# Front stage of a two-layer model: the routing weights are turned later and in another PSUM bank, the mixing product behind the next turn's first scores

## The chip, the cores and the metric

The kernel runs on one core of a Trainium2 chip. The core has five engines with a queue of their own each: TensorE (PE in the rows, PEld its weight loads), VectorE (DVE), ScalarE (ACT), GpSimd (POOL) and SyncE (SP), which here only issues the DMA transfers. Each engine takes its instructions in the order in which they were written, and waits for others at semaphores. The metric is device time of one execution in microseconds (us).

## What is computed

The reference is a two-layer model on 16 sequences of 512 tokens, width 128. The change is in the first layer alone:

```
x = x + linear_attention(layernorm(x))        # chunks, 8 heads, state carried over
x = x + moe(layernorm(x))                     # 16 experts, 4 used, plus a shared one

# linear attention
o = o / max(|q . cumsum(k)|, 1);  o = rmsnorm(o);  return o @ Wo        # "mixing"
# moe
scores = sigmoid(x @ gate.T);  cw = 2.5 * (top-4 weights inside the top-2 groups, normed)
y = sum_e cw[e] * (silu(x @ Wg[e]) * (x @ Wu[e])) @ Wd[e]  +  shared expert
return x + y
```

The second layer (a gated delta rule and a second mixture of experts) is computed by later stages, which the change doesn't touch.

## The kernel before

`front_phase` computes the whole first layer. It is written as one program for each engine, and all five walk through the same turns, `for i in range(-1, NSEQ + 2)`. Turn i works on four sequences at once, in a pipeline: `now` is sequence i (its attention), `then` is sequence i+1 (its layernorm, queries, keys, values), `past` is sequence i-1 (its routing), `main` is sequence i-2 (its experts). There are 16 sequences, so most turns hold all four.

The order on each engine is written out by hand, and semaphores tie them. The parts that matter here stand at the end of a turn:

- **TensorE** (`block.tensor`): `keys_values(c)`, four products into the bank `ok` that ScalarE copies out one after the other (`take_kv`); `down(c)`, four groups of nine products, which sum the experts' output in the bank `gp`, the last raising `y_sum`; the transposes of `cw` (the routing weights, L515 before), which wait for VectorE (`cw_ready`); the transposes of `on` (the normed attention output, L526), which wait for `on_ready`; the mixing product with `wo` (L533), which waits for ScalarE's copy `oT` and raises `mixed`. The next turn begins with `scores(0)` (L402) and `expert(0)` (L385, L387). The transposes of `cw`, those of `on` and the mixing product all go to one bank, `turned`.
- **VectorE**: the routing ranks the experts and ends with `cw` (L642); two operations make `on` (L702, L704); then it waits for `y_sum` and writes `xo` (L710), the finished sequence i-2; then it waits for `mixed` and writes `x1` (L714), the residual of sequence i. The next turn's first mask (L558) and statistics (L583) follow, later the statistics of a sequence that SP has loaded (`a_st<-a_xt`, L583).
- **ScalarE** copies `cwT` (L353) and `oT` (L357) out of `turned`.
- **SP** issues, in this order in each turn: the store of `cwT` to a scratch in HBM, `cw_rows` (L218); the store of the finished sequence from `xo` (L221), after `x_used`, which L710 raises; two loads that spread `cw_rows` over the partitions as `cws` (L227, 1 MB each); the load of the sequence after the next into `xt` (L197), after `x1_ready`.
- **GpSimd** multiplies the experts' activations by `cws` (L266, `weigh`), and does the powers of the norms.

Of the kernel before, what the change touches and what calls it, by code (L numbers as in the profile page):

```python
# [7 lines left out]
ACT = mybir.ActivationFunctionType  # L8
AX_X = mybir.AxisListType.X

P = 128
# [47 lines left out]
def front_phase(nc, x_in, x_out, cw_rows, wq_t, wk_t, wv_t, wo_t, norm_w, gate_t, gate_bias, wg_t, wu_t, wd_t,  # L59
# [4 lines left out]
    NC = SEQ // P  # L64
    VW = HP
    E, NG, K, TG, SCALE = 16, 4, 4, 2, 2.5
# [5 lines left out]
    with ExitStack() as ctx:  # L72
        def sb(name, shape):
            return ctx.enter_context(nc.sbuf_tensor("a_" + name, shape, F32))
        sem = semaphores(nc, ctx, "a")
# [98 lines left out]
        def have(p, n):  # L174
            return not isinstance(p, int) or 0 <= n < NSEQ
# [112 lines left out]
        @block.scalar  # L288
        def _(act):
            act.wait_ge(sem("parity"), 1)  # L290

            def iteration(p, q):
                i = 2 * p + q
                n, k, m = q, q - 1, q - 2

                def silu(b):
                    act.wait_ge(sem("gate_sum"), (NB + 1) * (i - 2) + b + 1)
                    if have(p, m - 1) or b >= 2:
                        act.wait_ge(sem("paired"), (NB + 1) * (i - 2) + b - 1)
                    act.activation(sil[:, b % 2, :], gp[:, :], ACT.Silu).then_inc(sem("silu"), 1)  # L300

                def silus(*blocks):
                    if have(p, m):
                        for b in blocks:
                            silu(b)

                def take_o(c):
                    if have(p, n):
                        act.wait_ge(sem("o_sum"), NC * i + c + 1)
                        act.activation(os[:, c, :, :], ok[:, 0:2 * P].rearrange("p (a t) -> p a t", a=2), ACT.Copy)\  # L310
                           .then_inc(sem("o_taken"), 1)

                silus(0)
                take_o(0)
                silus(1)
                if have(p, k):
                    act.wait_ge(sem("b_turned"), i)
                    act.activation(bhT[:, k % 2, :], turned[:, :], ACT.Copy).then_inc(sem("b_hT"), 1)
                silus(2)
                if have(p, k):  # L320
                    act.wait_ge(sem("logits"), i)
                    act.activation(ex[:, :, :], turned[:, 0:NC * E].rearrange("p (c e) -> p c e", e=E), ACT.Exp, scale=-1.0)\
                       .then_inc(sem("ex_ready"), 1)
                take_o(1)
                silus(3, 4)
                take_o(2)
                silus(5, 6)
                take_o(3)
                silus(7)
                if have(p, n + 1):  # L330
                    act.wait_ge(sem("h_turned"), i + 2)
                    act.activation(hT[:, :], turned[:, :], ACT.Copy).then_inc(sem("hT_ready"), 1)
                silus(8)
                if have(p, n + 1):
                    act.wait_ge(sem("qk_sum"), i + 2)
                    for a in range(2):
                        act.activation(qT[:, a, :], sc[:, 0, :], ACT.Identity, scale=parity[:, a:a + 1])
                    act.activation(kT[:, :], sc[:, 1, :], ACT.Copy).then_inc(sem("qkT_ready"), 1)

                def take_kv(c):  # L340
                    if have(p, n + 1):
                        act.wait_ge(sem("kv_sum"), NC * (i + 1) + c + 1)
                        act.activation(kt[:, c, :], ok[:, 0:P], ACT.Copy)
                        act.activation(v1[:, c, :, 0:HD], ok[:, P:2 * P].rearrange("p (h e) -> p h e", e=HD), ACT.Copy)\
                           .then_inc(sem("kv_taken"), 1)

                take_kv(0)
                take_kv(1)
                take_kv(2)
                if have(p, k):  # L350
                    act.wait_ge(sem("cw_turned"), i)
                    wait(act, sem("cw_stored"), 16 * (i - 1))
                    act.activation(cwT[:, :], turned[0:E, :], ACT.Copy).then_inc(sem("cwT_ready"), 1)  # L353
                take_kv(3)
                if have(p, n):
                    act.wait_ge(sem("o_turned"), i + 1)
                    act.activation(oT[:, :], turned[:, :], ACT.Copy).then_inc(sem("oT_ready"), 1)  # L357

            steps(act, iteration)

        @block.tensor
        def _(pe):
            def hold(s, value):
                if not isinstance(value, int) or value > 0:
                    pe.wait_ge(s, value)
                    pe.sem_inc(sem("passed"))
# [5 lines left out]
            def iteration(p, q):  # L372
# [4 lines left out]
                def expert(b):  # L377
                    if not main:
                        return
                    if b == 0:  # L380
                        hold(sem("b_hT"), i - 1)
                        hold(sem("x_used"), i - 2)
                    else:
                        hold(sem("silu"), (NB + 1) * (i - 2) + b)
                    pe.matmul(gp[:, :], wg[:, b, :], bhT[:, m % 2, :], start=True, stop=True).then_inc(sem("gate_sum"), 1)  # L385
                    hold(sem("paired"), (NB + 1) * (i - 2) + b)
                    pe.matmul(up[:, :], wu[:, b, :], bhT[:, m % 2, :], start=True, stop=True).then_inc(sem("up_sum"), 1)  # L387

                def scores(c):
                    if not now:  # L390
                        return
                    here = slice(c * P, (c + 1) * P)
                    if c == 0:
                        hold(sem("qkT_ready"), i + 1)
                        hold(sem("o_used"), i)
                    else:
                        hold(sem("probs"), NC * i + c)
                        hold(sem("state_ready"), CARRIED * i + c)
                    for a in range(2):
                        for j in range(G):  # L400
                            rows = slice(HP * j, HP * j + HP)
                            last = pe.matmul(sc[:, j, a * P:(a + 1) * P], kT[rows, here], qT[rows, a, here],  # L402
                                             start=True, stop=True)
                    last.then_inc(sem("scores"), 1)
                    if c == 0:
                        hold(sem("kv_taken"), NC * i + NC)
                    else:
                        hold(sem("o_taken"), NC * i + c)
                        for a in range(2):
                            for j in range(G):  # L410
                                rows = slice(HP * j, HP * j + HP)
                                pe.matmul(ok[rows, a * P:(a + 1) * P], state[rows, a, :], qT[rows, a, here],
                                          start=(a == 0), stop=False, skip_group_check=True)
# [47 lines left out]
                        last.then_inc(sem("y_sum"), 1)  # L461

                scores(0)
                expert(0)
                attend(0)
                expert(1)
# [40 lines left out]
                keys_values(1)  # L507
                down(1)
                keys_values(2)
                if past:  # L510
                    hold(sem("cw_ready"), i)
                    if then:
                        hold(sem("hT_ready"), i + 2)
                    for c in range(NC):
                        last = pe.transpose(turned[0:E, c * P:(c + 1) * P], cw[:, c, :], ident[:, :])  # L515
                    last.then_inc(sem("cw_turned"), 1)
                down(2)
                keys_values(3)
                if now:
                    hold(sem("on_ready"), i + 1)  # L520
                    if past:
                        hold(sem("cwT_ready"), i)
                    elif then:
                        hold(sem("hT_ready"), i + 2)
                    for c in range(NC):
                        last = pe.transpose(turned[:, c * P:(c + 1) * P],  # L526
                                            on[:, c * H:(c + 1) * H, :].rearrange("p h e -> p (h e)"), ident[:, :])
                    last.then_inc(sem("o_turned"), 1)
                down(3)
                if now:  # L530
                    hold(sem("oT_ready"), i + 1)
                    for c in range(NC):
                        last = pe.matmul(turned[:, c * P:(c + 1) * P], oT[:, c * P:(c + 1) * P], wo[:, :],  # L533
                                         start=True, stop=True)
                    last.then_inc(sem("mixed"), 1)

            steps(pe, iteration)

# [2156 lines left out]
```

## Time and profile before

| | |
|---|---|
| Median of 3 runs | 4158.87 us (4154.79 to 4166.24) |
| The profiled execution | 4156.53 us, of which the trace's span is 4153.9 |
| Front stage | from the start to about 924 us of the span |
| Its steady part, 149.11 to 785.05 us | 12 turns, 635.94 / 12 = 53.0 us each |
| Busy in the steady part | TensorE 532.37, VectorE 442.85, GpSimd 210.77, ScalarE 185.89 us |
| Granted TensorE clock there | 0.93 of full, on average |

A line of a timeline is an instruction, or several of one kind merged (xN; on TensorE a matmul of this type counts as more than one there). It gives the start in us from the span's start, the length, the engine, the line of the kernel, what is written and read, and in brackets how long the engine stood idle before it and which instruction released it. An engine that is idle, but for which nobody waits, costs nothing.

### The profile page before, as it was taken

How to read it: one execution, taken by the hardware profiler on the slowest of the kernel's cores; microseconds unless marked ns; L12 is line 12 of the kernel's file. 1: busy time of each engine (PE TensorE's matmuls, PEld its weight loads, DVE VectorE, ACT ScalarE, POOL GpSimd, SP SyncE). 2: the span in 40 equal slices, each digit the busy share in tenths (PEclk: the TensorE clock that was granted, in tenths of full speed). 3: DMA queues.
4: the chain of work that ended last, by engine and by line, in shares of the span. 5: the costliest groups of instructions: out<-in, count | busy, mean ns of one | idle time of the engine just before them, and what ended most of it. 6: DMA issues, size and time to landing. Idle time of an engine off the chain costs nothing. (4 is left out here: it accounts for less than half of the span.)

```text
span 4153.9 us, 156173 instructions
## 1 busy us (share of the span) xinstructions
PE 3444.7 (83%) x66741; PEld 2420.7 (58%) x66741; DVE 2957.8 (71%) x5649; ACT 1928.1 (46%) x3735; POOL 1728.7 (42%) x2578
## 2 busy tenths in 40 slices
PE   5888888864599999999999999999999985888860
PEld 3555555534366666676676667766766664555530
DVE  4777666635677787787787777777887652788749
ACT  1322222214455555555555555555555432677640
POOL 1333333321255655555656555655555551000001
PEclk8999999985799999999999999999999996999965
DMA  0222222229322222222222222222222221011115
GB/s 28 50 52 52 52 52 52 50 56 106 81 52 51 54 56 47 51 54 56 52 52 56 53 49 52 54 52 55 53 54 54 44 39 57 22 31 26 26 27 154
DMA packets 687681, 219.62 MB, mean 53 GB/s; under 512 B 529744, under 2 KB 660760, under 8 KB 686616
## 3 DMA queue, kind: packets, MB, share of 16 engines
q1 hardware_dynamic: 687000, 209.64, 25.7%
q8 instruction: 537, 8.80, 0.9%
q14 instruction: 144, 1.18, 0.1%
HBM read 155.16 MB, written 54.29 MB: 50 GB/s over the span
## 5 line engine op out<-in xcount | busy, mean ns | idle before, releaser
L1592 PE MATMUL d_pa<-d_wv,d_hs 128*128 128x512 f32 x1024 | 521.6, 645 | 5.2 <-issue 2.8
L1821 DVE SCALAR_TENSOR_TENSOR d_acc<-d_pa,d_cq,d_acc 128x512 f32<-128x512 f32 x576 | 431.2, 749 | 48.4 <-ACT d_acc L1407 32.8
L1384 POOL TENSOR_TENSOR d_prod<-d_ablk,d_tblk 128x15 f32<-128x15 f32 (+7 forms) x960 | 346.0, 360 | 220.7 <-DMA d_ablk<-a_blocks 148.0
L1388 POOL TENSOR_TENSOR d_tblk<-d_tblk,d_prod 128x28 f32<-128x28 f32 (+7 forms) x896 | 350.3, 391 | 70.2
L1374 POOL TENSOR_TENSOR d_f<-d_ms,d_mhalf 128x16 f32<-128x16 f32 x64 | 240.1, 3752 | 328.5 <-DVE d_ms L1875 328.5
L1369 POOL TENSOR_TENSOR d_dd<-d_dd,d_allowed 128x1024 f32<-128x1024 f32 x64 | 151.2, 2363 | 357.9 <-DVE d_dd L1854 357.9
L1592 PEld LDWEIGHTS d_pa<-d_wv,d_hs 128*128 128x128 f32 x1024 | 190.9, 201 | 186.6 <-issue 177.1
L1407 ACT ACTIVATE d_acc<-d_pa,d_cq 128x512 f32<-128x512 f32 x192 | 131.9, 687 | 330.6 <-PE d_pa L1567 328.5
L266 POOL TENSOR_TENSOR a_act<-a_act,a_cws 128x512 f32<-128x512 f32 x128 | 160.4, 1266 | 275.5 <-DMA a_cws<-cw_rows 159.3
L1567 PE MATMUL d_pa<-d_hq,d_wqk 128*128 128x259 f32 x768 | 224.8, 416 | 56.2 <-DVE d_acc L1821 29.9
L1821 DVE SCALAR_TENSOR_TENSOR d_acc<-d_pc,d_cq,d_acc 128x512 f32<-128x512 f32 x192 | 144.1, 751 | 100.2 <-ACT d_acc L1407 95.6
L1366 POOL TENSOR_TENSOR d_nr<-d_n,d_half_power 128x16 f32<-128x16 f32 x64 | 191.1, 2985 | 51.9 <-DVE d_n L1916 51.5
L300 ACT ACTIVATE a_sil<-a_gp 128x512 f32<-128x512 f32 x144 | 86.0, 597 | 263.8 <-PE a_gp L385 263.6
L387 PE MATMUL a_up<-a_bhT,a_wu 128*128 128x512 f32 x288 | 155.0, 620 | 62.1 <-DVE a_act L579 61.2
L2268 PE MATMUL e_xp<-e_w,e_yT 128*128 128x512 f32 x256 | 157.0, 698 | 46.6 <-ACT e_part L2154 46.6
L1567 PEld LDWEIGHTS d_pa<-d_hq,d_wqk 128*128 128x128 f32 x768 | 135.4, 196 | 87.5 <-issue 70.4
L2434 DVE TENSOR_REDUCE e_moe<-e_part 128x128 f32<-128x1152 f32 x64 | 136.4, 2132 | 64.0 <-ACT e_part L2154 57.1
L1419 ACT ACTIVATE d_kq<-d_acc 128x512 f32<-128x512 f32 x256 | 160.1, 625 | 34.4 <-DVE d_acc L1821 32.9
L2154 ACT ACTIVATE e_part<-e_xp,e_rt 128x128 f32<-128x128 f32 x512 | 143.3, 357 | 68.3 <-PE e_xp L2268 67.0
L458 PE MATMUL a_gp<-a_wd,a_act 128*128 128x128 f32 x1152 | 164.4, 306 | 9.3 <-POOL a_act L266 5.9
L458 PEld LDWEIGHTS a_gp<-a_wd,a_act 128*128 128x128 f32 x1152 | 160.0, 222 | 17.4 <-issue 15.7
L2132 POOL TENSOR_TENSOR e_yrstd<-e_yve,e_mhalf 128x4 f32<-128x4 f32 x16 | 16.1, 1006 | 368.7 <-DVE e_yve L2405 368.7
(385 smaller groups left out, 8606.7 us busy)
## 6 DMA issues: line engine op xcount, KB each, us to landing
a_cws<-cw_rows SPq DMA_DIRECT2D x32, 1024.0 KB, 10.2
d_dd<-running SPq DMA_DIRECT2D x128, 256.0 KB, 4.3
d_hs<-h_t SPq DMA_DIRECT2D x512, 32.0 KB, 2.5
t_blocks<-d_tblk SPq DMA_DIRECT2D x128, 128.0 KB, 1.7
a_blocks<-d_at SPq DMA_DIRECT2D x512, 16.0 KB, 1.8
d_ablk<-a_blocks SPq DMA_DIRECT2D x64, 128.0 KB
d_tt<-t_blocks SPq DMA_DIRECT2D x512, 16.0 KB
d_ti<-t_blocks SPq DMA_DIRECT2D x384, 16.0 KB, 1.9
```

The source lines that it names most:

```text
L266: pool.tensor_tensor(act_sb[:, b, :], act_sb[:, b, :], cws[:, m % 2, b, :], ALU.mult)\
L387: pe.matmul(up[:, :], wu[:, b, :], bhT[:, m % 2, :], start=True, stop=True).then_inc(sem("up_sum"), 1)
L458: last = pe.matmul(gp[:, c * P:(c + 1) * P], act_sb[:, b, c * P:(c + 1) * P], wd[:, b, :], start=(b == 0), stop=(b == NB))
L1366: pool.tensor_tensor(nr[:, :], n4[:, :], half_power[:, :], ALU.pow).then_inc(sem("nr_ready"), 1)
L1374: pool.tensor_tensor(f[:, :], ms[:, :], mhalf[:, :], ALU.pow).then_inc(sem("f_ready"), 1)
L1384: link(pool.tensor_tensor(prod[:, 0:n, 0:s + 1], ablk[:, s, s + 1:SB].unsqueeze(2).to_broadcast([P, n, s + 1]), tblk[:, 0, s, 0:s + 1].uns ...
L1388: link(pool.tensor_tensor(tblk[:, 0, s + 1:SB, 0:s + 1], tblk[:, 0, s + 1:SB, 0:s + 1], prod[:, 0:n, 0:s + 1], ALU.subtract))
L1419: act.activation(kq[:, n, j, kind, :, :, :].rearrange("p c b t -> p b c t"), acc[:, e % 2, :].rearrange("p (b c t) -> p b c t", b=2, t=CH) ...
L1567: last = pe.matmul(raw(p, u, e)[:, b, 0:QH], wqk[:, col * P:(col + 1) * P], hq[:, n, b, :], start=True, stop=True)
L1592: last = pe.matmul(pa[:, B + m, :], hs[:, u % 2, t, :], wv[:, t, cols(m)], start=(t == 0), stop=(t == TAPS - 1))
L1821: last = dve.scalar_tensor_tensor(out=own, in0=raw(p, u, e)[:, :, t:t + QT], scalar=cq[:, t, col:col + 1], in1=own, op0=ALU.mult, op1=ALU.add)
L2268: pe.matmul(xp[:, :], yT[:, m % 2, c * P:(c + 1) * P], w12[:, e0:e0 + 4, :].rearrange("p e d -> p (e d)"), start=True, stop=True).then_inc ...
```

## The change

Four things are moved. On TensorE the transposes of `cw` stand behind `down(2)` and `keys_values(3)`, where they stood ahead of both, and they write to bank 2 of the scores, `sc`, where they wrote to `turned`. The transposes of `on` stand behind `down(3)`, where they stood ahead of it. The mixing product leaves the end of the turn and stands behind `scores(0)` of the next one. On ScalarE the copy `cwT` reads the other bank and stands behind the fourth copy of keys and values. New waits go with it: the transposes of `cw` wait until VectorE has read the tokens out of `sc` (`o_used`), and `scores(0)`, which overwrites that bank, waits for `cwT_ready`. No operation is added or taken away.

```diff
--- before.py
+++ after.py
@@ -347,11 +347,11 @@
                 take_kv(0)
                 take_kv(1)
                 take_kv(2)
+                take_kv(3)
                 if have(p, k):
                     act.wait_ge(sem("cw_turned"), i)
                     wait(act, sem("cw_stored"), 16 * (i - 1))
-                    act.activation(cwT[:, :], turned[0:E, :], ACT.Copy).then_inc(sem("cwT_ready"), 1)
-                take_kv(3)
+                    act.activation(cwT[:, :], sc[0:E, 2, :], ACT.Copy).then_inc(sem("cwT_ready"), 1)
                 if have(p, n):
                     act.wait_ge(sem("o_turned"), i + 1)
                     act.activation(oT[:, :], turned[:, :], ACT.Copy).then_inc(sem("oT_ready"), 1)
@@ -393,6 +393,7 @@
                     if c == 0:
                         hold(sem("qkT_ready"), i + 1)
                         hold(sem("o_used"), i)
+                        hold(sem("cwT_ready"), i - 1)
                     else:
                         hold(sem("probs"), NC * i + c)
                         hold(sem("state_ready"), CARRIED * i + c)
@@ -461,6 +462,12 @@
                         last.then_inc(sem("y_sum"), 1)
 
                 scores(0)
+                if past:
+                    hold(sem("oT_ready"), i)
+                    for c in range(NC):
+                        last = pe.matmul(turned[:, c * P:(c + 1) * P], oT[:, c * P:(c + 1) * P], wo[:, :],
+                                         start=True, stop=True)
+                    last.then_inc(sem("mixed"), 1)
                 expert(0)
                 attend(0)
                 expert(1)
@@ -507,32 +514,25 @@
                 keys_values(1)
                 down(1)
                 keys_values(2)
+                down(2)
+                keys_values(3)
                 if past:
+                    hold(sem("o_used"), i + 1 if now else i)
                     hold(sem("cw_ready"), i)
+                    for c in range(NC):
+                        last = pe.transpose(sc[0:E, 2, c * P:(c + 1) * P], cw[:, c, :], ident[:, :])
+                    last.then_inc(sem("cw_turned"), 1)
+                down(3)
+                if now:
+                    hold(sem("on_ready"), i + 1)
                     if then:
                         hold(sem("hT_ready"), i + 2)
-                    for c in range(NC):
-                        last = pe.transpose(turned[0:E, c * P:(c + 1) * P], cw[:, c, :], ident[:, :])
-                    last.then_inc(sem("cw_turned"), 1)
-                down(2)
-                keys_values(3)
-                if now:
-                    hold(sem("on_ready"), i + 1)
-                    if past:
-                        hold(sem("cwT_ready"), i)
-                    elif then:
-                        hold(sem("hT_ready"), i + 2)
+                    elif past:
+                        hold(sem("ex_ready"), i)
                     for c in range(NC):
                         last = pe.transpose(turned[:, c * P:(c + 1) * P],
                                             on[:, c * H:(c + 1) * H, :].rearrange("p h e -> p (h e)"), ident[:, :])
                     last.then_inc(sem("o_turned"), 1)
-                down(3)
-                if now:
-                    hold(sem("oT_ready"), i + 1)
-                    for c in range(NC):
-                        last = pe.matmul(turned[:, c * P:(c + 1) * P], oT[:, c * P:(c + 1) * P], wo[:, :],
-                                         start=True, stop=True)
-                    last.then_inc(sem("mixed"), 1)
 
             steps(pe, iteration)
 
```

TensorE before, from the third product of keys and values in the end of a steady turn to the first scores of the next (`a_cw` are the routing weights, `a_on` the normed attention output, `a_wd` the experts' last weights; L458 is `down`, x9 one group):

```order
L448 MATMUL a_ok<-a_wkv,a_hT 128x256 [waits a_kv_taken]
L515 MATMUL a_turned<-a_ident,a_cw 16x128 [waits a_cw_ready,a_hT_ready]
L515 MATMUL a_turned<-a_ident,a_cw 16x128 x3
L458 MATMUL a_gp<-a_wd,a_act 128x128 x9
L448 MATMUL a_ok<-a_wkv,a_hT 128x256 [waits a_kv_taken]
L526 MATMUL a_turned<-a_ident,a_on 128x128 [waits a_on_ready,a_cwT_ready]
L526 MATMUL a_turned<-a_ident,a_on 128x128 x3
L458 MATMUL a_gp<-a_wd,a_act 128x128 x9
L533 MATMUL a_turned<-a_wo,a_oT 128x128 [waits a_oT_ready]
L533 MATMUL a_turned<-a_wo,a_oT 128x128 x3
L402 MATMUL a_sc<-a_qT,a_kT 128x128 [waits a_qkT_ready,a_o_used]
L402 MATMUL a_sc<-a_qT,a_kT 128x128 x7
```

The same place now; lines below L396 have moved by one, those further down by some more:

```order
L449 MATMUL a_ok<-a_wkv,a_hT 128x256 [waits a_kv_taken]
L459 MATMUL a_gp<-a_wd,a_act 128x128 x9
L449 MATMUL a_ok<-a_wkv,a_hT 128x256 [waits a_kv_taken]
L523 MATMUL a_sc<-a_ident,a_cw 16x128 [waits a_o_used,a_cw_ready]
L523 MATMUL a_sc<-a_ident,a_cw 16x128 x3
L459 MATMUL a_gp<-a_wd,a_act 128x128 x9
L533 MATMUL a_turned<-a_ident,a_on 128x128 [waits a_on_ready,a_hT_ready]
L533 MATMUL a_turned<-a_ident,a_on 128x128 x3
L403 MATMUL a_sc<-a_qT,a_kT 128x128 [waits a_qkT_ready,a_o_used,a_cwT_ready]
L403 MATMUL a_sc<-a_qT,a_kT 128x128 x7
L468 MATMUL a_turned<-a_wo,a_oT 128x128 [waits a_kv_taken,a_oT_ready]
L468 MATMUL a_turned<-a_wo,a_oT 128x128 x3
```

The group of nine and the product of keys and values that stood behind the transposes of `cw` now stand ahead of them, the last group stands ahead of the transposes of `on`, and the scores ahead of the mixing product.

ScalarE before, from the third copy of keys and values (L343 and L344 are one copy's two halves) to the copy of the transposed attention output:

```order
L343 ACTIVATE a_kt<-a_ok 128x128 [waits a_kv_sum]
L344 ACTIVATE a_v<-a_ok 128x8x16
L353 ACTIVATE a_cwT<-a_turned 16x512 [waits a_cw_stored,a_cw_turned]
L343 ACTIVATE a_kt<-a_ok 128x128 [waits a_kv_sum]
L344 ACTIVATE a_v<-a_ok 128x8x16
L357 ACTIVATE a_oT<-a_turned 128x512 [waits a_o_turned]
```

And now:

```order
L343 ACTIVATE a_kt<-a_ok 128x128 [waits a_kv_sum]
L344 ACTIVATE a_v<-a_ok 128x8x16
L343 ACTIVATE a_kt<-a_ok 128x128 [waits a_kv_sum]
L344 ACTIVATE a_v<-a_ok 128x8x16
L354 ACTIVATE a_cwT<-a_sc 16x512 [waits a_cw_stored,a_cw_turned]
L357 ACTIVATE a_oT<-a_turned 128x512 [waits a_o_turned]
```

The copy of the turned routing weights has changed places with the fourth copy of keys and values, and reads `sc`.

## Rows read from the trace of the kernel before

**Rows 1.** Waits, 149 to 744 us: total us, times, longest.

```profile
DVE a_xo L710 <- PE a_gp L458: 80.5, 12, 7.4
...
PE a_turned L515 <- DVE a_cw L642: 47.6, 12, 4.0
...
DVE a_st L583 <- DMA a_xt<-in_x: 33.5, 11, 3.8
```

**Rows 2.** Timeline of VectorE, one steady turn.

```profile
466.89 0.22 DVE L642 TENSOR_TENSOR a_cw<-a_w,a_wrec 128x64 f32<-128x64 f32 x1
...
467.75 0.69 DVE L704 TENSOR_TENSOR a_on<-a_on,a_nw 128x512 f32<-128x512 f32 x1
...
474.63 0.69 DVE L710 TENSOR_TENSOR a_xo<-a_xh,a_gp 128x512 f32<-128x512 f32 x1 [6.19 <-PE a_gp L458]
...
475.46 0.69 DVE L714 TENSOR_TENSOR a_x<-a_xt,a_turned 128x512 f32<-128x512 f32 x1
...
489.55 0.87 DVE L583 BATCH_NORM_STATS2 a_st<-a_xt 128x6 f32<-128x128 f32 x4 [2.75 <-DMA a_xt<-in_x]
```

**Rows 3.** Timeline of the DMA-issuing queue, the same turn.

```profile
469.08 0.33 SPq L218 DMA_DIRECT2D cw_rows<-a_cwT  x1
...
475.96 1.28 SPq L227 DMA_DIRECT2D a_cws<-cw_rows  x2
...
477.35 0.60 SPq L197 DMA_DIRECT2D a_xt<-in_x  x1
```

**Rows 4.** Timeline of TensorE, the same turn.

```profile
467.41 0.89 PE L515 MATMUL a_turned<-a_ident,a_cw 128*16 128x128 f32 x4 [3.97 <-DVE a_cw L642]
468.09 3.56 PE L458 MATMUL a_gp<-a_wd,a_act 128*128 128x128 f32 x18
471.48 0.60 PE L448 MATMUL a_ok<-a_wkv,a_hT 128*128 128x256 f32 x2
471.92 0.60 PE L526 MATMUL a_turned<-a_ident,a_on 128*128 128x128 f32 x4
472.35 2.17 PE L458 MATMUL a_gp<-a_wd,a_act 128*128 128x128 f32 x18
474.36 1.06 PE L533 MATMUL a_turned<-a_wo,a_oT 128*128 128x128 f32 x8
475.35 0.73 PE L402 MATMUL a_sc<-a_qT,a_kT 32*128 32x128 f32 x16
```

**Rows 5.** Timeline of TensorE in two earlier turns.

```profile
106.39 1.13 PE L533 MATMUL a_turned<-a_wo,a_oT 128*128 128x128 f32 x8 [0.78 <-ACT a_oT L357]
...
149.64 0.60 PE L515 MATMUL a_turned<-a_ident,a_cw 128*16 128x128 f32 x4 [3.98 <-DVE a_cw L642]
```

**Rows 6.** Stretches of TensorE: us, busy (instructions), granted clock, DMA.

```profile
467.50:471.00 3.50, 3.50 (x18) 0.51 0.06 13
172.00:176.00 4.00, 2.08 (x8) 1.00 0.00 0
440.00:444.00 4.00, 3.86 (x28) 0.57 0.01 4
```

**Rows 7.** Timeline of TensorE: the gaps in the last two of those stretches.

```profile
174.82 1.10 PE L387 MATMUL a_up<-a_bhT,a_wu 128*128 128x512 f32 x2 [1.88 <-DVE a_act L579]
...
440.14 1.93 PE L387 MATMUL a_up<-a_bhT,a_wu 128*128 128x512 f32 x2 [1.82 <-DVE a_act L579]
```

**Rows 8.** DMA issues in two stretches; last column us to landing.

```profile
cw_rows<-a_cwT SPq DMA_DIRECT2D x16, 32.0 KB, 3.2
...
cw_rows<-a_cwT SPq DMA_DIRECT2D x1, 32.0 KB, 1.6
```

**Rows 9.** Timeline of VectorE and GpSimd: a small operation alone, and beside GpSimd.

```profile
443.19 0.18 DVE L619 TENSOR_TENSOR a_lo<-a_sf 128x32 f32<-128x32 f32 x1
...
811.08 1.30 DVE L619 TENSOR_TENSOR a_lo<-a_sf 128x32 f32<-128x32 f32 x1
...
807.38 4.95 POOL L266 TENSOR_TENSOR a_act<-a_act,a_cws 128x512 f32<-128x512 f32 x4 [9.53 <-DVE a_act L579]
```

## The prediction, made before the changed kernel was run

> **What bounds the kernel now.** I read the waits of the front stage's steady part first, because no engine is busy all the time there and the question is who stands still for whom. Three waits meet in every turn: VectorE waits for the experts' sum before it can write the finished sequence (80.5 us in 12 turns, 6.7 each); TensorE waits for the routing weights before it can transpose them (47.6, 4.0 each); VectorE waits for a loaded sequence, its x row (33.5 in 11, 3.0 each) [rows 1]. The timelines of one turn show that they are one ring. VectorE ends the attention output at 468.44 and stands still for 6.19 us until L710 at 474.63 [rows 2]. SP releases the two loads of the weights 1.33 us later, at 475.96, and the x row behind them [rows 3]; the x row lands at 489.55, 13.6 us after the first of those issues, and VectorE stands before it for 2.75 us [rows 2]. From there VectorE works its way to the next routing weights, and the ring closes. The reader should see where the 6.19 us come from [rows 4]: TensorE stands 3.97 us for the weights, with two of the four groups of `down` still undone; then come the transposes, a group at half speed, keys and values, the other transposes, the last group. So VectorE waits for TensorE, which has waited for VectorE.
>
> The half speed is in the trace too. The granted clock from 467.5 to 471.0 is 0.51, that is 1.2 instead of 2.4 GHz [rows 6], after the gap of 3.97 us; the group of 18 rows lasts 3.56 us in it, and 2.17 after it [rows 4].
>
> **The change, step by step.** I take the turn of rows 2 to 4 and set TensorE's new order into it. Nothing is added or removed, so every price is that of an instruction shown.
>
> *The gap is filled.* `down(2)` takes 2.01 us at full clock (from 472.35 to the start at 474.36) and keys and values 0.44 (471.48 to 471.92) [rows 4]. Both are ready earlier, and go into the 3.97 us; 3.97 - 2.01 - 0.44 = 1.5 us of gap are left. The weights come no earlier, so the transposes start at 467.41 as before.
>
> *The experts' sum.* At full clock four transposes hold the engine 0.43 us (471.92 to 472.35). `down(3)` then starts at 467.84, and 2.28 us after a start VectorE has the sum (472.35 to 474.63) [rows 2, 4]: 470.12. VectorE is free at 468.44, so it waits 1.7 us where it waited 6.7 on the mean of 12 turns [rows 1]. **5.0 us a turn**, 4.5 in the turn shown, more where the half clock reached further.
>
> *The mixing product.* The transposes of the attention output move behind `down(3)`: start 467.84 + 2.01 = 469.85, end 0.60 later. The copy that ScalarE makes of them held TensorE for 0.78 us at the one place where nothing lay between [rows 5], so mixing could start at 470.45 + 0.78 = 471.23. The scores ahead of it need 0.66 us (475.35 to 476.01, when `expert(0)` begins); they fit into that wait and cost nothing. If the copy were ready at once they would cost these 0.66 us. Mixing gives x1 at most 1.10 us after its start (474.36 to 475.46) [rows 2, 4]: 472.33, where it was 475.46. VectorE now waits about 1.5 us between L710 and L714, and x1 comes only **3.1 us** earlier.
>
> *Does the ring take the 5.0 or the 3.1?* The loads are released by the finished sequence: 470.12 + 1.33 = 471.45 instead of 475.96. The x row needs x1, which ends at 473.0; SP is then just done with the loads, whose issue lasts 1.28 [rows 3]. It lands behind them, at 471.45 + 13.6 = 485.1. VectorE, 3.1 us earlier, reaches that place at 489.55 - 2.75 - 3.1 = 483.7 and still waits 1.4. So the ring goes by the loads, and the whole 5.0 counts; the wait for x1 only eats into the wait for the x row. GpSimd, which weighs with the same loads, moves with them.
>
> *The new waits.* The transposes of `cw` wait for the tokens' bank, which VectorE reads ahead of its routing, so long before `cw` itself. `scores(0)` waits for the copy of `cw`; from the end of the transposes, 0.60 us at full clock [rows 5], that is 468.01, to the scores at 470.28 (469.85 + 0.43) it has 2.3 us. Neither is last. If the copy came late, `scores(0)` and the mixing product behind it would be late by as much, and x1 with them. The ScalarE swap costs nothing, since keys and values now come ahead of the weights.
>
> *The store of `cw_rows`.* The loads also wait for it. It is issued at 469.08 [rows 3], and lands 1.6 us later at one place, 3.2 on the median of 16 [rows 8]: 470.7 or 472.3, against 471.45. The lower costs nothing, the upper 0.8 a turn, 10 in all. I take the lower, since in its stretch the store was the only transfer, as it will be here.
>
> *The clock.* After the remaining 1.5 us gap it may still fall. Gaps of 1.5 to 1.95 us with no other shortly before occur ten times before turn 15; in eight the clock stayed at 1.00, as after 1.88 us at 174.82, in two it fell, as after 1.82 at 440.14 (0.57) [rows 6, 7]. Behind a second such gap within 5 us it fell in six of ten, but no gap stands close ahead of this one. A fall costs `down(3)` 4.07 - 0.43 - 2.01 = 1.6 us (467.41 to 471.48) [rows 4]. Two in ten of 12 turns: 4 us. The bounds are 0 and 12 x 1.6 = 19.
>
> **The sum.** Twelve turns at 5.0: 60. The three last turns load no x row; there only x1 or the finished sequence counts, about 3.0 each: 9. The clock takes 4 back. 65 us of gain, against the profiled execution's 4156.5 (span 4153.9): 4091.5. The median of the runs shown lies 2.3 above that execution; so I forecast 4094, 1.6% less. The first turns, without experts, are left at zero.
>
> **The rivals.**
>
> *The clock falls at the filled gap in every turn.* For it: the transposes behind the gap are short, and the gap is only a little shorter than the two after which it fell. Against it: eight of ten. Gain 12 x 3.4 + 3 x 1.4 = 45, time 4114.
>
> *The store lands late.* The larger landing time holds the loads: 10 us less gain, 4104. The store is a transfer of 32 KB, and nothing else is under way there.
>
> *Nothing is gained.* The ring would have to close elsewhere, by a transfer that takes as much longer as it starts earlier. For it: the x row waits behind 2 MB of loads. Against it: the same loads stood at the same place before, and the way from their issue to the x row was 13.6 us however early they started. Time 4159.
>
> *Slower: GpSimd's weighing meets VectorE's small operations.* One such operation lasts 0.18 us alone and 1.30 while GpSimd weighs [rows 9]. The group masks hold eight of them: 8 x 1.12 = 9.0 us. If the weighing came to lie on all of them in each turn, 9.0 would be lost for 5.0 gained: 12 x 4.0 - 9 = 39 us more, 4198. It decides from five operations hit in a turn. Against it: the x row lands behind the weights and VectorE waits for it, so both engines keep their distance. The Trainium skill, "SBUF — State Buffer", section "Who interferes with whom", states the mechanism: a VectorE instruction with two inputs in SBUF contends with a GpSimd instruction that reads SBUF, and the one that comes second is blocked for the whole instruction. The trace agrees: 1.30 beside a weighing of 1.24 (4.95 / 4). By that rule any shift between the two engines can cost as much as this change gains.
>
> **How the numbers follow.** The forecast 0.66, clock falls 0.18, late store 0.07, nothing gained 0.05, slower 0.04. The range reaches from 4075, if the clock never falls and TensorE's second slow stretch in some turns goes too, to 4122, where the clock rival and part of the late store come together; it holds the first three cases. About 0.3% (12 us) is what a measurement of this kernel can tell from no change; faster than that 0.91, within it 0.05, slower 0.04.
>
> **What would show it.** Right, if VectorE's wait before L710 falls from 6.7 to about 1.7, a wait of 1.5 appears before L714, the one for the x row shrinks to 1.4 and stays above zero, TensorE's gap before the transposes of `cw` is 1.5, the granted clock behind it is 1.00, and a turn lasts 48 us instead of 53. The clock rival shows as 0.5 behind the gap and a wait of 3.3 before L710; the late store as loads that leave more than 1.4 us after L710; the slower rival as group-mask operations above 1 us. I am wrong altogether if the x row lands more than 14 us after the loads' issue, or if VectorE reaches it after it has landed: then the 3.1 of x1, not the 5.0, would set the turn.

## The result and the profile after

| | before | changed |
|---|---|---|
| Median | 4157.41 us, 4 runs (4154.79 to 4166.24) | 4068.02 us, 4 runs (4062.73 to 4073.12) |
| The profiled execution | 4156.53 us | 4062.73 us |
| Its last L710 (end of the front stage) | 921.6 us | 847.4 us |

The ratio is 0.9779 (0.9763 to 0.9796), 2.2% less time. Faster, as forecast; but 26 us below the forecast of 4094 and 7 below the range's lower end.

The waits of the steady part of the changed kernel (total us, times, longest; 140 to 700 us), to set beside [rows 1]:

```profile
DVE a_x L714 <- PE a_turned L468: 19.1, 12, 1.7
DVE a_st L583 <- DMA a_xt<-in_x: 19.0, 12, 1.9
DVE a_xo L710 <- PE a_gp L459: 18.3, 12, 1.5
...
PE a_sc L523 <- DVE a_cw L642: 16.5, 12, 1.4
```

VectorE's wait for the experts' sum is 1.5 a turn instead of 6.7, the new one for the mixing product 1.6, that for the x row 1.6 instead of 3.0; TensorE stands 1.38 for the weights instead of 3.97. One turn of VectorE, as in [rows 2]:

```profile
480.98 0.22 DVE L642 TENSOR_TENSOR a_cw<-a_w,a_wrec 128x64 f32<-128x64 f32 x1
...
481.84 0.69 DVE L704 TENSOR_TENSOR a_on<-a_on,a_nw 128x512 f32<-128x512 f32 x1
484.06 0.69 DVE L710 TENSOR_TENSOR a_xo<-a_xh,a_gp 128x512 f32<-128x512 f32 x1 [1.53 <-PE a_gp L459]
486.34 0.69 DVE L714 TENSOR_TENSOR a_x<-a_xt,a_turned 128x512 f32<-128x512 f32 x1 [1.59 <-PE a_turned L468]
...
499.41 0.87 DVE L583 BATCH_NORM_STATS2 a_st<-a_xt 128x6 f32<-128x128 f32 x4 [1.82 <-DMA a_xt<-in_x]
```

TensorE in the same turn, as in [rows 4]:

```profile
481.35 0.60 PE L523 MATMUL a_sc<-a_ident,a_cw 128*16 128x128 f32 x4 [1.29 <-DVE a_cw L642]
481.78 2.17 PE L459 MATMUL a_gp<-a_wd,a_act 128*128 128x128 f32 x18
483.79 0.60 PE L533 MATMUL a_turned<-a_ident,a_on 128*128 128x128 f32 x4
484.32 0.73 PE L403 MATMUL a_sc<-a_qT,a_kT 32*128 32x128 f32 x16
485.17 1.13 PE L468 MATMUL a_turned<-a_wo,a_oT 128*128 128x128 f32 x8
```

The group behind the transposes lasts 2.17 us, not 3.56: full clock. The DMA-issuing queue, as in [rows 3], and the landing of the store (last column, us), as in [rows 8]:

```profile
482.74 0.33 SPq L218 DMA_DIRECT2D cw_rows<-a_cwT  x1
484.84 0.36 SPq L221 DMA_DIRECT2D x<-a_xo  x1
485.40 1.27 SPq L227 DMA_DIRECT2D a_cws<-cw_rows  x2
487.12 0.38 SPq L197 DMA_DIRECT2D a_xt<-in_x  x1
...
cw_rows<-a_cwT SPq DMA_DIRECT2D x1, 32.0 KB, 1.6
```

The loads go 1.34 us behind L710 (485.40 - 484.06), as before. VectorE goes on with the x row 14.0 us behind them in this turn (499.41 - 485.40) and 13.6 in that of [rows 2, 3]; but single turns differ, and the mean of 12 turns is 13.81 now and 13.91 before, so the x row comes no later behind the loads. The granted clock (last but two) of one filled gap and of the steady part, as in [rows 6]; the second fence is the kernel before over its steady part:

```profile
480.50:484.50 4.00, 3.15 (x30) 2.96 (x34) 2.33 (x7) 0.70 (x3) 0.00 (x0) 1.00 0.04 8
149.00:684.00 535.00, 467.11 (x4040) 292.17 (x4038) 411.45 (x1098) 173.15 (x346) 194.48 (x122) 1.00 0.28 59
```

```profile
149.00:744.00 595.00, 499.52 (x4059) 322.49 (x4060) 411.04 (x1092) 172.71 (x347) 193.21 (x121) 0.93 0.24 51
```

The small operations of the group masks, and GpSimd near them, as in [rows 9]:

```profile
505.01 0.19 DVE L618 TENSOR_TENSOR a_hi<-a_sf 128x32 f32<-128x32 f32 x1
505.12 0.18 DVE L619 TENSOR_TENSOR a_lo<-a_sf 128x32 f32<-128x32 f32 x1
...
502.40 2.50 POOL L266 TENSOR_TENSOR a_act<-a_act,a_cws 128x512 f32<-128x512 f32 x2
```

GpSimd's two products end at 504.90 (502.40 + 2.50) and these operations start behind them: they don't meet. Only L617, just ahead of them, still runs beside the second product, and it does so in both kernels (0.64 us now, 0.63 before). Last, all 16 of L710 and, of a later, unchanged stage, the 64 steps of the delta rule (nanoseconds least, median, most; then first and last start). Before:

```profile
L710 DVE TENSOR_TENSOR a_xo<-a_xh,a_gp x16: 686/687/690, 156.8 to 921.6; 128x512 f32<-128x512 f32 x16
...
L1374 POOL TENSOR_TENSOR d_f<-d_ms,d_mhalf x64: 2899/3825/3827, 1176.4 to 3454.0; 128x16 f32<-128x16 f32 x64
```

Changed:

```profile
L710 DVE TENSOR_TENSOR a_xo<-a_xh,a_gp x16: 687/689/690, 150.8 to 847.4; 128x512 f32<-128x512 f32 x16
...
L1374 POOL TENSOR_TENSOR d_f<-d_ms,d_mhalf x64: 2901/3827/3829, 1105.6 to 3363.7; 128x16 f32<-128x16 f32 x64
```

The front stage ends 74.2 us earlier. The spans differ by 93.7 (4153.9 - 4060.2); the other 19.5 lie behind it, where no instruction was changed, and in sum all of it in the delta steps, from the first of these starts to the last: 2277.6 us before, 2258.1 now.

### The profile page after: what moved, and what is told of

Same layout as the page of the kernel before. It is cut to its first block and busy times, and to the rows that moved or that the text cites. A ratio compares the mean times of both kernels' runs of the same rounds, so it can differ in the third digit from the quotient of the medians.

```text
span 4060.2 us, 156189 instructions
## 1 busy us (share of the span) xinstructions
PE 3399.8 (84%) x66741; PEld 2384.7 (59%) x66741; DVE 2955.8 (73%) x5649; ACT 1930.6 (48%) x3735; POOL 1732.1 (43%) x2578
## 5 line engine op out<-in xcount | busy, mean ns | idle before, releaser
L1821 DVE SCALAR_TENSOR_TENSOR d_acc<-d_pc,d_cq,d_acc 128x512 f32<-128x512 f32 x192 | 144.2, 751 | 98.2 <-ACT d_acc L1407 93.7
L387 PE MATMUL a_up<-a_bhT,a_wu 128*128 128x512 f32 x288 | 153.8, 616 | 55.9 <-DVE a_act L579 55.0
L1523 ACT ACTIVATE d_sums<-d_pb 128x128 f32<-128x128 f32 x64 | 17.8, 278 | 307.1 <-PE d_pb L1635 307.1
L385 PE MATMUL a_gp<-a_bhT,a_wg 128*128 128x512 f32 x288 | 159.0, 634 | 2.4 <-DVE a_xo L710 0.9
```

Of the source, the lines that this page charges most:

```text
L1821: last = dve.scalar_tensor_tensor(out=own, in0=raw(p, u, e)[:, :, t:t + QT], scalar=cq[:, t, col:col + 1], in1=own, op0=ALU.mult, op1=ALU.add)
```

## The experiments

The first four ran on one chip, where the kernel before had a median of 4175.29 us; the next four on a second (4163.37), the last three on a third (4169.64). "Front" is the start of the last L710 in the profiled execution; in the result above it was 921.6 before and 847.4 changed. On the first of these chips neither of the two kernels was profiled as it is, so the fronts there are compared with these; one and the same program's front differed by up to 5 us between chips (last experiments), and smaller differences between chips are not to be told apart.

**The transposes of `cw` alone.** They move behind `down(2)` and into the new bank; those of `on` stay ahead of `down(3)`, the mixing product at the turn's end. Against the changed kernel:

```diff
-                down(3)
                 if now:
                     hold(sem("on_ready"), i + 1)
...
                     last.then_inc(sem("o_turned"), 1)
+                down(3)
+                if now:
+                    hold(sem("oT_ready"), i + 1)
...
```

> The first part of the change alone: the transposes of cw behind down(2) and keys_values(3), in the scores' bank; the transposes of the attention output stay ahead of down(3), the mixing product at the turn's end. Ring theory (the turn goes by when the experts' sum lets the finished sequence out): the attention output is ready at 468.44 in the turn of rows 2, down(3) can start 0.4 us behind its transposes, about 469.2, and the sum is there at 471.5: a wait of 3.0 before L710, 3.7 less than the 6.7 of before. 12 turns and three tails give 50 to 55 us; the last L710 starts at about 868 us of the span (921.6 before, 847.4 after). Rival, that the turn goes by x1: x1 comes as early here as with the whole change or earlier, and the front stage would end at 847 or before.

4134.55 us, ratio 0.9892 (0.9852 to 0.9932), front 886.2: 35 us gained, where 868 was expected. TensorE in two turns:

```profile
501.09 0.60 PE L517 MATMUL a_sc<-a_ident,a_cw 128*16 128x128 f32 x4 [1.30 <-DVE a_cw L642]
502.57 0.63 PE L526 MATMUL a_turned<-a_ident,a_on 128*128 128x128 f32 x4 [0.88 <-DVE a_on L704]
503.03 2.17 PE L459 MATMUL a_gp<-a_wd,a_act 128*128 128x128 f32 x18
...
550.50 0.60 PE L517 MATMUL a_sc<-a_ident,a_cw 128*16 128x128 f32 x4 [1.38 <-DVE a_cw L642]
551.99 1.09 PE L526 MATMUL a_turned<-a_ident,a_on 128*128 128x128 f32 x4 [0.88 <-DVE a_on L704]
552.87 3.20 PE L459 MATMUL a_gp<-a_wd,a_act 128*128 128x128 f32 x18
```

In both the engine stood a second time, 0.88 us for `on`. In the first turn the clock held, and VectorE waited 3.04 us before L710, as expected. In the second it fell behind the second gap: the transposes took 1.09 us instead of 0.63, the group 3.20 instead of 2.17, and the wait was 4.49. Of the 13 turns to 761 us, seven had a wait above 4.4 and six one of 3.0; what decides between them stays open, as the gaps are the same. So the place of the `on` transposes pays twice (that of the mixing product pays nothing, as a later version shows): `down(3)` comes earlier, and fills a second gap, behind which the clock fell in half of the turns.

**The other two moves alone.** `on` transposes behind `down(3)`, mixing behind the scores; the `cw` transposes where they stood, in `turned`. Against the changed kernel:

```diff
-                down(2)
-                keys_values(3)
                 if past:
                     hold(sem("cw_ready"), i)
...
                     last.then_inc(sem("cw_turned"), 1)
+                down(2)
+                keys_values(3)
                 down(3)
```

> The other parts alone: the transposes of the attention output behind down(3), the mixing product behind the next scores; the transposes of cw stay where they were. Ring theory: the gap of 4 us and the half clock behind it stay, the sum comes only 0.4 us earlier, x1 comes later than before but still ahead of the x row: last L710 at about 915, time 4152, not to be told from before. Rival, that these two moves carry the gain: 880 or less.

4163.91 us, ratio 0.9974 (0.9953 to 0.9995), front 915.7. Its waits:

```profile
DVE a_xo L710 <- PE a_gp L458: 64.4, 11, 7.0
DVE a_st L583 <- DMA a_xt<-in_x: 20.0, 11, 2.4
DVE a_x L714 <- PE a_turned L467: 17.5, 11, 1.7
```

TensorE still stands 3.97 us for the weights. The wait before L714 is there, but takes only from that for the x row. Alone the two parts gain 35 and 6 us in the front stage, both at once 74: the second part brings most of what it brings only when the first has filled the gap ahead of it.

**The old bank.** The changed order, but the `cw` transposes in `turned`; the order of two waits returns with it.

```diff
-                    hold(sem("o_used"), i + 1 if now else i)
                     hold(sem("cw_ready"), i)
+                    if then:
+                        hold(sem("hT_ready"), i + 2)
...
-                        last = pe.transpose(sc[0:E, 2, c * P:(c + 1) * P], cw[:, c, :], ident[:, :])
+                        last = pe.transpose(turned[0:E, c * P:(c + 1) * P], cw[:, c, :], ident[:, :])
```

> The order of the changed kernel, but the transposes of cw go to the old bank, and the transposes of the attention output wait for the copy of cw as before. Ring theory: the copy ends about 1.2 us before down(3) is through, so nobody waits for it; front stage as in the changed kernel, last L710 at 847 to 849. Rival, that the other bank is what makes it possible: the copy holds the transposes, x1 and the mixing product late by 1 us a turn or more, 855 or later.

4110.12 us, ratio 0.9836 (0.9796 to 0.9875), front 851.0, 2 us above what was expected and well below the 855 of the rival. The bank is not what matters. VectorE's weights and TensorE's transposes:

```profile
484.95 0.23 DVE L642 TENSOR_TENSOR a_cw<-a_w,a_wrec 128x64 f32<-128x64 f32 x1
...
485.47 0.60 PE L523 MATMUL a_turned<-a_ident,a_cw 128*16 128x128 f32 x4 [1.53 <-DVE a_cw L642]
```

They start 0.52 us behind the weights, as before [rows 2, 4]; in the changed kernel 0.37 (480.98 to 481.35). There `cw_ready` is the last wait ahead of the transposes; here, as before, one that has long been met (`hT_ready`) follows it. That it is this wait, and not the bank, the kernel before shows: in its last two turns there is no further sequence, so the second wait is left out, the bank is the old one, and the transposes start 0.37 us behind the weights:

```profile
835.12 0.22 DVE L642 TENSOR_TENSOR a_cw<-a_w,a_wrec 128x64 f32<-128x64 f32 x1
...
835.49 1.01 PE L515 MATMUL a_turned<-a_ident,a_cw 128*16 128x128 f32 x4 [4.68 <-DVE a_cw L642]
```

The second wait costs 0.15 us a turn. Each such wait of TensorE in this stage also raises a semaphore (`hold`), so the 0.15 us are for both.

**The gap filled with work for nothing.** The kernel before with four extra products ahead of the wait for the weights, whose result is not used.

```diff
                 if past:
+                    if main:
+                        for _ in range(4):
+                            pe.matmul(up[:, :], wu[:, 0, :], bhT[:, m % 2, :], start=True, stop=True)
                     hold(sem("cw_ready"), i)
```

> The kernel before, with four products of 128x512 into the free bank up, which nobody reads, ahead of the wait for cw: TensorE does not stand still, but nothing is done earlier. This prices the clock alone. Theory that the half clock is part of the 6.7 us: at full clock the sum comes 0.43 + 2.01 + 0.44 + 0.43 + 2.28 = 5.6 us behind the start of the transposes, a wait of 4.6 before L710, 2.1 less a turn, about 28 us in all, last L710 at 894. Rival, that the clock is of no account and only the order counts: 921, as before.

4146.12 us, ratio 0.9919 (0.9895 to 0.9944), front 893.6. TensorE, and the granted clock of its steady part:

```profile
501.75 3.60 PE L513 MATMUL a_up<-a_bhT,a_wu 128*128 128x512 f32 x8
505.88 0.60 PE L518 MATMUL a_turned<-a_ident,a_cw 128*16 128x128 f32 x4 [0.53 <-DVE a_cw L645]
506.31 2.17 PE L458 MATMUL a_gp<-a_wd,a_act 128*128 128x128 f32 x18
...
149.00:710.00 561.00, 502.77 (x4053) 308.98 (x4051) 406.35 (x1079) 170.53 (x342) 193.38 (x121) 0.98 0.25 53
```

Useless work makes the kernel faster, since the group behind the gap runs at 2.4 GHz: 2.17 us instead of 3.56. The clock alone is worth 28 of the 74 us (921.6 - 893.6; 29 between the medians on that chip). The order of the work, on top of that, brings the other 46; what the order would bring at the lower clock was not tried.

**The changed kernel and the one before, on other chips.** No edit; these ask whether the 15 to 20 us behind the front stage belong to the change.

> The kernel before once more, unchanged, on the chip on which the next three run. In the first pair of traces the stages behind the front one take 3232 us before and 3213 with the change, though no instruction there differs; in the four runs above they take 3250 to 3260 whatever the kernel. Theory, that these stages differ from one execution or chip to the next by some 20 us, and that the change does nothing there: they take as long here as in the run of the changed kernel beside it, within 12 us. Rival, that the change shortens them (by where its code lies, or when they begin): 15 to 20 us longer here.

> The changed kernel once more, unchanged, beside the kernel before on one chip. Theory, that the change gains in the front stage alone: 74 us of it there, and the same in the whole time, within 5: a ratio of 0.981 to 0.983. Rival, that it also shortens the later stages by 15 to 20 us: 0.978 or less.

> The changed kernel itself. Theory (the change gains 71 to 74 us in the front stage alone, and the later stages vary from execution to execution): last L710 at 847 to 853 us, ratio to the kernel before between 0.978 and 0.984, some 70 to 90 us less. Rival (placement of the instructions in memory sets the later stages, and the change has moved it): the stretch behind the last L710, 3213 and 3239 us in two executions, comes out the same as in one of the two for every execution here, and another one in the next kernel, which differs in placement alone.

On the second chip the kernel before has a front of 923.6, and 3230.6 us behind it. The changed kernel took 4093.51 us there, ratio 0.9825 (0.9796 to 0.9855), and 4091.76 on the third, ratio 0.9821 (0.9793 to 0.9849): 73 and 75 us of gain by these ratios, 70 and 78 between the medians. The front stage gained 71.3 on the second chip (923.6 - 852.3). The changed kernel's rows on the second chip, then on the third:

```profile
L710 DVE TENSOR_TENSOR a_xo<-a_xh,a_gp x16: 686/689/690, 152.8 to 852.3; 128x512 f32<-128x512 f32 x16
...
L1374 POOL TENSOR_TENSOR d_f<-d_ms,d_mhalf x64: 2901/3827/3830, 1116.7 to 3398.9; 128x16 f32<-128x16 f32 x64
```

```profile
L710 DVE TENSOR_TENSOR a_xo<-a_xh,a_gp x16: 686/689/689, 152.8 to 851.0; 128x512 f32<-128x512 f32 x16
...
L1374 POOL TENSOR_TENSOR d_f<-d_ms,d_mhalf x64: 2900/3825/3827, 1119.3 to 3408.4; 128x16 f32<-128x16 f32 x64
```

The front is within 5 us everywhere. The delta steps of one and the same program take 2258.1, 2282.2 and 2289.1 us, and its time behind the last L710 is 3212.8, 3239.2 and 3263.3 (the last execution is the longest of its chip's six, 4117.33); the kernel before has 3232.3 and 3230.6. So the change doesn't shorten the later stages as such: on the second chip they took 8.6 us longer with it (3239.2 - 3230.6). But the extra 15 us of the result are not one odd execution either: its four times of the changed kernel (4062.73 to 4073.12) all lie below the lowest on the other two chips (4076.89 and 4081.14). Why they do stays open. A slower clock accounts for little of it: in the delta steps of the result TensorE was busy for 2136.33 us before and 2132.59 now, 3.7 of the 19.5, at a granted clock of 0.98 in both.

**Instructions shifted in memory.** Semaphore increments that nobody waits for, at the start of TensorE's program: 240 in the changed kernel, 16 in the one before.

```diff
+            for _ in range(240):
+                pe.sem_inc(sem("passed"))
             pe.wait_ge(sem("ident"), 2)
```

> The changed kernel with 240 semaphore increments at the start of TensorE's program, ahead of its first wait, where the engine waits for the weights anyway: every later TensorE instruction lies elsewhere in memory. Theory (variation between executions): the ratio's interval overlaps that of the unshifted kernel, medians within 12 us, last L710 at 847 to 853. Rival (placement): over 15 us apart, in the delta stage, last L710 unchanged.

> The kernel before with 16 semaphore increments at the start of TensorE's program. Theory (variation between executions): ratio 1.000 within 0.003, last L710 at 919 to 926. Rival (placement): 10 to 20 us faster or slower than before, all of it behind the last L710.

The 16 gave 4174.35 us, ratio 1.0018 (1.0001 to 1.0035), front 925.0: no 10 to 20 us. The 240 gave 4118.43, ratio 0.9878 (0.9852 to 0.9904), front 870.1. The expectation took them to be hidden, with a front of 847 to 853 and medians within 12 us; both were missed, as they were not hidden. TensorE starts at 38.02 us,

```profile
38.02 1.09 PE L504 MATMUL a_turned<-a_ident,a_h 128*128 128x128 f32 x4 [38.02 <-issue]
```

where it starts at 18.36 in the unshifted kernel on that chip. That is 19.7 us, and the front is 19.1 later (870.1 - 851.0). Without the 19.7 the ratio would be 0.983 (0.9805 to 0.9857, an estimate), which overlaps the unshifted kernel's, and 3246.0 us behind the last L710 lies among the others. Neither shift shows an effect of placement in memory; they moved TensorE's instructions alone, by two distances.

**Mixing at the turn's end.** The changed kernel with the mixing product behind the `on` transposes, ahead of the next turn's scores.

```diff
                     last.then_inc(sem("o_turned"), 1)
+                if now:
+                    hold(sem("oT_ready"), i + 1)
+                    for c in range(NC):
+                        last = pe.matmul(turned[:, c * P:(c + 1) * P], oT[:, c * P:(c + 1) * P], wo[:, :],
+                                         start=True, stop=True)
+                    last.then_inc(sem("mixed"), 1)
```

> The changed kernel, with the mixing product back at the turn's end, ahead of the next scores. Ring theory: mixing begins when the copy is there, at the same time; the scores, the mask behind x1 and the experts come 0.7 us later on TensorE, but the x row lands after all of them, and VectorE waits 1.6 for it. Last L710 within 2 us of the changed kernel's. Rival, that putting the scores into the wait carries part of the gain: 0.7 a turn, 10 us later.

4084.63 us, ratio 0.9816 (0.9771 to 0.986), front 852.8 against 852.3. The scores in the wait for the copy gain nothing, as their delay costs nothing.

**A third buffer for x.** The loads of x are issued a turn earlier, ahead of the weights, into one of three buffers.

```diff
-        xt = sb("xt", [P, 2, NC, D])
+        xt = sb("xt", [P, 3, NC, D])
...
                 n, k, m = q, q - 1, q - 2
+                if have(p, n) and have(p, n + 2):
+                    hold(sem("x1_ready"), i)
+                    load(p, n + 2)
```

> The changed kernel with a third buffer for x, so that each sequence is loaded a whole turn ahead: VectorE no longer waits for the x row (1.6 us a turn). Ring theory: the ring opens at that place; up to 1.6 us a turn, 19 in all, and the next limit is VectorE's own work. Rival, which the prediction named as its slower case: with the wait gone VectorE runs ahead of the weights, GpSimd weighs while VectorE does small operations with two inputs, and each that it meets lasts 1.1 us longer; two of them a turn give the 1.6 us back, three or more make it slower than the changed kernel. To be read in the rows of L614 to L624: some above 1 us.

4083.68 us, ratio 0.9821 (0.9791 to 0.9851), front 843.6: 8.6 less than the changed kernel on that chip, too little to be told apart in the whole time. The wait for the x row, 1.6 a turn (19.7 in 12), is gone; but a turn is only 0.5 shorter (47.83 to 47.33). VectorE and GpSimd:

```profile
500.97 1.05 DVE L617 TENSOR_TENSOR a_sf<-a_score,a_bias 128x64 f32<-128x64 f32 x1
502.05 1.16 DVE L618 TENSOR_TENSOR a_hi<-a_sf 128x32 f32<-128x32 f32 x1
...
500.66 2.50 POOL L266 TENSOR_TENSOR a_act<-a_act,a_cws 128x512 f32<-128x512 f32 x2
```

VectorE now reaches the group masks while GpSimd weighs: L618 takes 1.16 us, 0.19 in the changed kernel, and most turns have two operations near or above 1 us, as the rival had it. On the mean of 12 turns VectorE begins the statistics of the x row 1.7 us earlier behind the loads, but needs 1.2 more from there to the next weights (30.78 instead of 29.56), of which L618 alone is 1.0.

## Why the prediction was right in direction and wrong in size

*The ring and its closing* were right. It goes by the loads: the wait for the x row stayed above zero (predicted 1.4, mean 1.58), so the whole gain before L710 counted, not that of x1. The new wait before L714 was 1.6 (1.5), the issue of the loads 4.42 us behind `cw` (4.56). The starts of the instructions close the ring, on the mean of 12 turns:

| from | to | before | changed |
|---|---|---|---|
| weights, L642 | their transposes | 0.52 | 0.37 |
| transposes | finished sequence, L710 | 7.74 | 2.71 |
| L710 | issue of the loads, L227 | 1.33 | 1.33 |
| loads | statistics of the x row, L583 | 13.91 | 13.81 |
| statistics | next weights, L642 | 29.50 | 29.46 |
| one turn | | 53.00 | 47.67 |

The second line is the change: 5.03 us, where 5.0 was forecast. The prediction's sign for being wrong altogether, an x row more than 14 us behind the loads, was drawn too close: the kernel before passes it in some turns, the changed one in two of 12 (14.01 and 14.10), and VectorE still waits.

*The first wrong step* stands in "The gap is filled": "The weights come no earlier, so the transposes start at 467.41 as before". They do start 0.15 us earlier behind the weights, because the wait for them is now the last one. L710 waited 1.53 instead of 1.7. With this, 0.11 from the x row and 0.04 from there to the weights, a turn fell by 5.32, not 5.0: 64 us in 12 turns instead of 60.

*The clock term* of 4 was not there. It was taken from gaps of 1.5 to 1.95 us; the gap that was left is 1.38, and the clock never fell behind it in the steady part. The first turns gave 1.4 instead of nothing. The last turns gave 9.0 as forecast, but by luck: from weights to weights, and then to the last L710, they gave 4.5, 1.1 and 3.3, not 3.0 each. Front stage: 74.2 instead of 65, 9 mis-sized.

*The step that put the result outside the range* is a term that the sum and the range leave at nothing without a reason: the time behind the front stage. "65 us of gain, against the profiled execution's 4156.5" takes these 3230 us as fixed, from one execution and three times of the kernel before, and no bound of the range allows for them. They are not fixed: one program needed 3213 to 3263 us there. Of the 26 us below the forecast the front stage is 9, the later stages are 15 (89.4 us between the medians less 74.2), and 1.5 come from the median before, which a fourth execution moved from 4158.87 to 4157.41. Neither the 9 nor the 15 alone would have left the range.

The bound itself, "from 4075, if the clock never falls and TensorE's second slow stretch in some turns goes too", had both its conditions met and was still given for a wrong reason. The clock never fell behind the filled gap. The other slow stretch, behind a gap before the experts' L387 [rows 7], came in eight of the 12 turns before and in one now; but it lies in the way from the x row to the next weights, and VectorE needs 29.46 us for that now and needed 29.50 before.

On the second and third chip the changed kernel's medians, 4093.5 and 4091.8, lie at the forecast, and the forecast's ratio (4094 to 4158.87, 0.9844) lies within both intervals; that is in part luck, as the front stage gained more than forecast there too. What makes the delta steps vary stays open; the two shifts give no sign that it is placement in memory.

*The rivals.* The clock rival did not come true in the change itself, but it is what the version with `cw` alone runs into. The late store did not come: 1.6 us to landing. That nothing is gained was refuted by the result. The slower rival did not come true because the x row still came last; its mechanism is real, as the third buffer shows. The Trainium skill, "SBUF — State Buffer", section "Who interferes with whom", has a VectorE instruction with two inputs in SBUF and a GpSimd instruction that reads SBUF contend, and the one that comes second is blocked for the whole of the other's instruction. The trace agrees: in the version with the third buffer L618 ends at 503.21 (502.05 + 1.16), where GpSimd's two products end at 503.16 (500.66 + 2.50).

## What to carry to other kernels

When two engines wait for each other once a turn, look for work in the queue behind the waiting instruction that doesn't need what it waits for, and put it ahead: here that took 5.3 us off a turn of 53 without one operation less, and of the 74 us in the front stage 28 could be had by keeping the clock up alone. Such a gain has to be followed round the ring to the wait that closes it, and the next slack can be worth less than its length: here the wait for the x row was 1.6 us a turn and its removal gave 0.5, since VectorE and GpSimd, which it had held apart, then met. Judge a front-stage edit of under 2% by the stage's own end and on more than one chip, and give the forecast's range the spread of the stages that are not touched.

## What the runs showed that was not expected

- Two short gaps close together were followed by a lower clock where the first alone was not: 1.38 and 0.88 us, 1.5 apart, in seven of 13 turns; 1.38 alone in no turn of the changed kernel's steady part. The same two gaps stood in the other six turns, where the clock held.
- A wait that is already met, standing behind the one that comes last, costs TensorE 0.15 us here, together with the semaphore that it raises (0.52 against 0.37 from the weights to the transposes; 0.37 also in the last two turns of the kernel before, which leave that wait out).
- A semaphore increment at the start of TensorE's program took at most 0.16 us (38.02 / 240).
- The same program's delta steps differ by 31 us between executions on three chips (2258.1 to 2289.1), while its front stage differs by 5.
